# A two-stage graph network on one core: another order of the steps in the five engine queues of the first stage

**Profiler page.** One profiled execution on the slowest core, in us unless ns is written; L12 is line 12 of the kernel. 1 busy time (PEld: TensorE's weight loads), 2 busy tenths in 40 slices (PEclk: granted clock), 3 DMA queues, 4 the chain that ended last, 5 costly groups with the idle time before them and its releaser, 6 DMA issues. The chain is left out here.

```text
span 4022.9 us, 50869 instructions
## 1 busy us (share of the span) xinstructions
PE 2822.4 (70%) x11374; PEld 1908.1 (47%) x11374; DVE 2913.5 (72%) x9378; ACT 2000.7 (50%) x5100; POOL 2138.4 (53%) x1733
## 2 busy tenths in 40 slices
PE   5777777777776777777756888888888885444343
PEld 3444444444444444444424766666777664222221
DVE  6999998899988989899957788777777772111111
ACT  4655655565555555555625555555555552222221
POOL 5444434344433434343403666666666666888887
PEclk8888887888878888788866666666666665555555
DMA  6522222222222222222212333233333322333333
GB/s 232 201 97 85 84 83 78 82 90 82 84 75 82 87 72 82 89 82 79 70 57 56 62 68 61 60 60 60 60 60 60 60 37 19 31 31 31 31 31 29
DMA packets 232537, 289.46 MB, mean 72 GB/s; under 512 B 119233, under 2 KB 145656, under 8 KB 229158
## 3 DMA queue, kind: packets, MB, share of 16 engines
q1 hardware_dynamic: 147078, 198.64, 16.1%
q0 software_dynamic: 81536, 62.76, 11.1%
q10 hardware_dynamic: 3744, 26.36, 1.7%
HBM read 153.61 MB, written 135.74 MB: 72 GB/s over the span
## 5 line engine op out<-in xcount | busy, mean ns | idle before, releaser
L453 POOL DMA_INDIRECT room<-in_x_dram,room x392 | 412.5, 1052 | 415.2 <-issue 281.0
L553 POOL TENSOR_TENSOR room<-room,wb_row 128x1024 f32<-128x1024 f32 x98 | 195.0, 1990 | 757.4 <-DVE room L683 757.4
L961 PE MATMUL bank<-w_c,room 128*128 128x128 f32 x3136 | 525.8, 338 | 80.9 <-DVE room L732 80.9
L961 PEld LDWEIGHTS bank<-w_c,room 128*128 128x128 f32 x3136 | 506.8, 253 | 91.3 <-issue 91.3
L948 PE MATMUL bank<-room,w_g 128*128 128x512 f32 x784 | 455.0, 709 | 65.3 <-ACT room L858 64.5
L866 ACT ACTIVATE room<-bank,z_bias 128x512 f32<-128x512 f32 x392 | 246.2, 679 | 420.4 <-PE bank L948 420.4
L936 PE MATMUL bank<-ident,room 128*128 128x128 f32 x784 | 156.6, 333 | 328.3 <-ACT room L850 328.3
L1131 POOL DMA_INDIRECT agg<-room x196 | 311.6, 1590 | 67.1 <-issue 58.9
L1519 PE MATMUL bank<-room 128*128 128x64 f32 (+1 forms) x1568 | 344.4, 392 | 0.0
L1153 POOL DMA_INDIRECT out_dram<-room x196 | 307.6, 1569 | 66.6 <-issue 58.9
L936 PEld LDWEIGHTS bank<-ident,room 128*128 128x128 f32 x784 | 104.2, 166 | 476.3 <-ACT room L850 389.0
(11 more groups left out here) (193 smaller groups left out, 6618.1 us busy)
## 6 DMA issues: line engine op xcount, KB each, us to landing
room<-in_x_pairs_dram SPq DMA_DIRECT2D x98, 512.0 KB, 4.1
out_dram<-room SPq DMA_DIRECT2D x98, 512.0 KB, 2.9
agg<-zeros ACTq DMA_DIRECT2D x25, 1024.0 KB
room<-in_dst_row_dram SPq DMA_DIRECT2D x49, 256.5 KB
room<-in_attrT_dram SPq DMA_DIRECT2D x49, 256.0 KB
xd_dram<-room SPq DMA_DIRECT2D x49, 256.0 KB, 3.1
q_dram<-room SPq DMA_DIRECT2D x49, 256.0 KB, 3.5
room<-q_dram SPq DMA_DIRECT2D x49, 256.0 KB
```

Source lines behind the costliest of these rows:

```text
L453: pool.indirect_dma_start(to, None, dram, bass.IndirectOffsetOnAxis(ap=index, axis=0), bounds_check=last_row, oob_is_err=False).then_inc(s ...
L961: last = pe.matmul(tiles(D_O)[:, j], d_rz[:, e * H2 + h, j * P:(j + 1) * P], w2_c[:, h], start=(h == 0), stop=(h == H2 - 1))
```

**Starting point.**

| What | Before |
|---|---|
| Median of 3 runs (lowest, highest) | 4022.55 us (4019.82, 4023.67) |
| The profiled execution: time, span | 4024.72 us, 4022.9 us |
| DVE busy, whole span | 2913.5 us (72%) |
| PE busy, whole span | 2822.4 us (70%) |
| ACT, POOL busy, whole span | 2000.7 us (50%), 2138.4 us (53%) |
| Granted TensorE clock, mean over the span | 0.714 of full speed |

**Task.**

```python
# x: (100000, 128) f32; 25,000 edges, dst sorted
h = relu(layernorm(x))
# attention over the edges ("f" steps: forward pass over groups of 512 edges)
k, q, v = h @ Wk, h @ Wq, edge_attr_128 @ Wv
e = exp(logits(k[src], q[dst]) - segment_max[dst]); den = segment_sum(e, dst)
he = segment_sum(v * e / den[dst], dst)                # zero for nodes without an edge
beta = sigmoid(concat(he, h, he - h) @ W_beta)
u = layernorm(beta * h + (1 - beta) * he) * g + b
x1 = x + layernorm(relu(u @ W_ff1) @ W_ff2 + u_before_ff)   # residual of the gated sum
# second layer: gather, filter, segment_sum over the same edges, two small products
out = x1 + ssp(agg @ w_o1 + b_o1) @ w_o2 + b_o2
```

**Change tried.** The lists given to `walk` are reordered in all five queues, and some lags change. POOL: the products of a block one tick later, the base sum at lag 3 instead of 2, the eight gathers of a group in one tick. DVE: `d_result` goes from the head to the fourth place, `d_clipped` is split (its four `bn_stats` become `d_stats_of_v`), and `d_residual(1)` moves behind `d_shift` and `d_clipped`. ACT: `f_keys` at lag 5 instead of 6. SP: stores and spills ahead of loads, with other lags. No instruction is added or removed.

```diff
@@ -502,8 +502,8 @@
                     sp.dma_start(node_rows(out, at), d_out[:, k]).then_inc(d_stored[k], 16)
 
 
-                walk(sp, GROUPS, [(EACH, 0, d_load), (SPARSE, 1, f_load), (SPARSE, 5, f_spill_rows), (SPARSE, 11, f_spill_q),
-                                  (EACH, 6, d_store)], (1, 2 * T), ROUND)
+                walk(sp, GROUPS, [(SPARSE, 12, f_spill_q), (EACH, 7, d_store), (SPARSE, 4, f_spill_rows), (SPARSE, 1, f_load),
+                                  (EACH, 0, d_load)], (1, 2 * T), ROUND)
                 nodes_stored(sp)
 
             @block.gpsimd
@@ -560,8 +560,8 @@
                     pool.tensor_tensor(d_xc[:, k].rearrange("p (q t d) -> p q t d", q=PAIRS, t=2), by_node(d_x[:, k]), c_b_pairs, ALU.add)\
                         .then_inc(d_xc_done, 1)
 
-                walk(pool, GROUPS, [(EACH, 2, d_base), (SPARSE, 1, f_gathers((0, 1, 2, 3))), (SPARSE, 2, f_gathers((4, 5, 6, 7))),
-                                    (EACH, 0, d_products)], (1, 5), ROUND)
+                walk(pool, GROUPS, [(EACH, 1, d_products), (EACH, 3, d_base), (SPARSE, 1, f_gathers((0, 1, 2, 3))),
+                                    (SPARSE, 1, f_gathers((4, 5, 6, 7)))], (1, 5), ROUND)
 
             @block.vector
             def _(dve):
@@ -681,6 +681,10 @@
                     dve.wait_ge(d_xbn_done, a.done())
                     after(dve, d_un_done, a.done(2))
                     dve.tensor_tensor(by_pair(d_v[:, s]), by_pair(d_x[:, k]), stat_of_pairs(d_xbn[:, s], 1), ALU.max).then_inc(d_v_done, 1)
+
+                def d_stats_of_v(a):
+
+                    s, k = a.slot(2), a.slot(U)
                     dve.wait_ge(d_v_done, a.done())
                     for q in range(PAIRS):
                         last = dve.bn_stats(d_vbn[:, s, q * 6:(q + 1) * 6], d_v[:, s, q * 2 * D:(q + 1) * 2 * D])
@@ -754,11 +758,11 @@
                                                         d_xc[:, k, j * D:(j + 1) * D], ALU.mult, ALU.add)
                     last.then_inc(d_out_done, 1)
 
-                walk(dve, GROUPS, [(EACH, 5, d_result), (SPARSE, 9, f_sums), (SPARSE, 8, f_divisors), (SPARSE, 7, f_flags),
-                                   (EACH, 1, d_dots), (SPARSE, 7, f_maxima), (SPARSE, 6, f_products), (EACH, 3, d_residual(0)),
-                                   (EACH, 1, d_gates), (EACH, 0, d_stats), (EACH, 3, d_residual(1)), (EACH, 1, d_shift),
-                                   (SPARSE, 7, f_denominators), (SPARSE, 4, f_shift), (EACH, 0, d_clipped), (EACH, 3, d_stats_of_y),
-                                   (SPARSE, 3, f_stats)], (1, 5, 2 * T), ROUND)
+                walk(dve, GROUPS, [(SPARSE, 9, f_sums), (EACH, 1, d_dots), (SPARSE, 7, f_flags), (EACH, 5, d_result),
+                                   (SPARSE, 7, f_maxima), (SPARSE, 6, f_products), (EACH, 3, d_residual(0)), (EACH, 1, d_gates),
+                                   (EACH, 0, d_stats), (SPARSE, 8, f_divisors), (EACH, 1, d_shift), (EACH, 0, d_clipped),
+                                   (SPARSE, 7, f_denominators), (SPARSE, 4, f_shift), (EACH, 3, d_residual(1)),
+                                   (EACH, 0, d_stats_of_v), (EACH, 3, d_stats_of_y), (SPARSE, 3, f_stats)], (1, 5, 2 * T), ROUND)
 
             @block.scalar
             def _(act):
@@ -876,10 +880,10 @@
                     after(act, d_out_done, a.done(U))
                     act.activation(d_rstdy[:, a.slot(U)], d_lny[:, s], ACT.Exp, scale=-0.5).then_inc(d_rstdy_done, 1)
 
-                walk(act, GROUPS, [(EACH, 0, zero_piece), (SPARSE, 6, f_keys), (EACH, 2, d_transposed(0)), (EACH, 1, d_exps),
-                                   (SPARSE, 7, f_exps), (SPARSE, 5, f_relus), (SPARSE, 4, f_roots), (EACH, 2, d_hidden(0)),
-                                   (EACH, 1, d_roots_of_u), (EACH, 2, d_transposed(1)), (EACH, 0, d_roots), (EACH, 2, d_hidden(1)),
-                                   (EACH, 1, d_normed), (SPARSE, 4, f_normed), (SPARSE, 7, f_reciprocals), (EACH, 3, d_roots_of_y)], (1,), ROUND)
+                walk(act, GROUPS, [(EACH, 0, zero_piece), (EACH, 1, d_exps), (EACH, 2, d_transposed(0)), (SPARSE, 7, f_exps),
+                                   (SPARSE, 4, f_roots), (SPARSE, 5, f_relus), (EACH, 1, d_roots_of_u), (EACH, 2, d_transposed(1)),
+                                   (EACH, 2, d_hidden(0)), (EACH, 0, d_roots), (SPARSE, 4, f_normed), (EACH, 2, d_hidden(1)),
+                                   (EACH, 1, d_normed), (SPARSE, 5, f_keys), (SPARSE, 7, f_reciprocals), (EACH, 3, d_roots_of_y)], (1,), ROUND)
 
             @block.tensor
             def _(pe):
@@ -963,9 +967,9 @@
                         last.then_inc(d_o_done[e], 1)
                     return step
 
-                walk(pe, GROUPS, [(EACH, 2, d_transposes(0)), (EACH, 3, d_down(0)), (EACH, 2, d_up(0)), (SPARSE, 6, f_logits),
-                                  (SPARSE, 5, f_transposes), (EACH, 2, d_transposes(1)), (EACH, 3, d_down(1)), (SPARSE, 8, f_spreads),
-                                  (EACH, 2, d_up(1)), (SPARSE, 5, f_products)], (1, 5), ROUND)
+                walk(pe, GROUPS, [(EACH, 3, d_down(0)), (SPARSE, 5, f_transposes), (EACH, 2, d_transposes(0)), (EACH, 2, d_up(0)),
+                                  (EACH, 3, d_down(1)), (EACH, 2, d_transposes(1)), (SPARSE, 8, f_spreads), (EACH, 2, d_up(1)),
+                                  (SPARSE, 5, f_products), (SPARSE, 6, f_logits)], (1, 5), ROUND)
 
 
         nc.clear_and_free_semaphores(signals)
```

**Effect.** The edit saved 3.9% of the run time.

| What | Before | After |
|---|---|---|
| Median (lowest, highest), 4 runs each | 4021.19 us (4016.55, 4023.67) | 3863.94 us (3855.69, 3879.3) |
| Ratio, 95% interval | | 0.9614 (0.9591 to 0.9636) |
| The profiled execution: time, span | 4024.72 us, 4022.9 us | 3879.3 us, 3877.6 us |
| DVE busy, whole span | 2913.5 us (72%) | 2810.1 us (72%) |
| Granted TensorE clock, mean over the span | 0.714 | 0.731 |

The kernel is 157 us faster (4021.19 - 3863.94). The two memsets of DVE that open the second stage date the end of the first: the timeline of the kernel before has

What follows compares the result with a forecast made beforehand. DVE was taken to bound the first stage. Terms of 1.2 + 0.9 = 2.1 us a tick over 98 ticks gave 205 us, less a quarter 150 us: 3870 us predicted, range 3815 to 3955.

Steps and rivals of the forecast that it cites:

- What bounds the kernel: First stage: DVE is busy 455 of 500 us; only its remaining idle time and its slowed instructions can be won.
- The wait for the second down-projection: DVE before `d_residual(1)`: waits 103.8 us in 86 ticks, 1.2 us a tick, which the new order wins.
- The result beside the base sum: DVE's eight result instructions: 3.94 us beside POOL's base sum, 2.19 alone; 1.4 us a tick lost, 0.9 won back.
- The reduction by a quarter: Taken off the 205 us for PE's clock, 0.82 and perhaps lower, and a longer drain, leaving 150 us.
- the idle time at the loop's turns: DVE in front of L753: a part of 25 us, counted within the 2.1 us a tick at best.
- The way to a slower kernel: Behind `d_clipped`: POOL's additions shut out `f_denominators` and `f_shift` 4.4 us a tick, time about 4250 us; chance of slower 0.07.

**Why the prediction was right.**

**What bounds the kernel.** The forecast said that DVE bounds the first stage and only its idle time and its slowed instructions can be won. Right: the first stage shrank by 155.4 us, of 157 us in all, without an instruction less, and moving steps in VectorE's list alone made the kernel 129 us faster, while the four other lists alone made it 53 us slower. The main cause of the outcome is VectorE's new order: its result instructions no longer run beside GpSimd's base sum (296.2 to 213.6 us busy), and its second residual has more work ahead of it while TensorE computes the down-projection that it needs (wait of 130.3 to 48.4 us). With that residual alone moved behind the clipping the wait fell to 38.9 us at a granted clock of 0.81 against 0.83, so it is the order and not TensorE's clock that takes the wait away.

**The wait for the second down-projection.** Said: 1.2 us a tick, all of it gone. Measured: 130.3 to 48.4 us, 0.84 us a tick over 98 ticks. The mechanism was right, the size 1.4 times what came back: 118 us were counted over 98 ticks, and 82 came.

**The result beside the base sum.** Said: VectorE's result instructions lose 1.4 us a tick beside GpSimd's base sum, and 0.9 of it would come back. Measured: 82.6 us, 0.84 us a tick. The size was right, the way to it was not: the 1.4 us came from the mean of 454 ns for one instruction against 274 ns, which is an eighth of the 2.19 us that eight of them span. But consecutive instructions overlap: where nothing disturbs them their mean is 340 ns and eight span 2.18 us. The busy time of the same group, which counts overlaps once, gave the loss properly: 263.7 us / 86 ticks = 3.07 us, less 2.19 = 0.88 us a tick. Nearly all of this came back, not two thirds of 1.4. That the term was right is luck in part: a loss read too large, times a share guessed too small.

**The two are one sum.** The forecast added them. The runs show that they lean on each other: with the result alone moved the instructions took 80 us less but the kernel only 43 us, since the wait for TensorE grew by 31 us; with the second residual alone moved both losses shrank (by 91 and 61 us), but the kernel gained 74 us, since a wait of 69.8 us for ScalarE's inverse root appeared before the shift. This third link was not in the forecast. The whole change takes care of it, with the inverse root ahead of the hidden layer on ScalarE; with this step of the changed kernel put behind the hidden layer's first half and the copy of the second half's transposes, the kernel took 4173.76 us and the wait was 367.5 us.

**The reduction by a quarter.** The forecast took 55 us off 205 for PE's clock and a longer drain. Neither happened: the granted clock rose from 0.83 to 0.88 between 200 and 1900 us, and from the last result instruction to the end of the stage it took 36.6 us before and 34.2 us after. What fell short was the wait, 36 us less than counted, with the result 6 us less, and the idle time at the loop's turns, which grew from 25.1 to 36.4 us where the forecast had hoped for a part of it. On the other side 16.4 us of DVE's busy time went that no term had. The 150 us lie so near the 157 by luck: the allowance for two things that did not happen covered others of the same size.

**The way to a slower kernel.** `f_denominators` and `f_shift`, with two operands in SBUF, could have been shut out by GpSimd's product and base sum right behind the clipping. They were not: VectorE starts first and GpSimd is the one that waits. The timeline of the changed kernel (L683 is the clipping, L646 the scan of `f_denominators`, L553 GpSimd's product, L736 the second residual):

```profile
1234.60 1.23 DVE L683 TENSOR_TENSOR room<-room 128x1024 f32<-128x1024 f32 x1
1235.74 1.27 DVE L646 TENSOR_TENSOR_SCAN room<-room 8x512 f32<-8x512 f32 x1
1236.11 2.69 POOL L553 TENSOR_TENSOR room<-room,wb_row 128x1024 f32<-128x1024 f32 x1 [1.57 <-DVE room L683]
1236.93 1.09 DVE L736 SCALAR_TENSOR_TENSOR room<-room,bank 128x128 f32<-128x128 f32 x4
```

The scan takes its usual 1.27 us; the product on GpSimd takes 2.69 us beside it instead of 1.99, over the stage 2200 ns in the mean instead of 1990, and GpSimd has the time.

**What stays open.** The four other lists are worth 28 us on top of VectorE's, and the shift's wait of 69.4 us is gone with them; but the inverse root's move was never tried alone on top of VectorE's full list, and most of that wait came back under other names (the wait for TensorE went from 24.5 to 48.4 us, the idle time at the loop's turns from 23.1 to 36.4). With three moves alone (the result, the second residual, and ScalarE's inverse root ahead of the hidden layer) 99 us were won. Between this and VectorE's full list (3919.29 and 3891.95 us) the traces show 16 us of DVE's busy time, a part of which goes with the clipping split from its statistics, and 18 us of idle time, with a wait of 37.5 us of `f_divisors` at its old place; neither step was tried alone.

**What to carry to other kernels.**

In a software pipeline over in-order queues, put between two steps that hand a buffer back and forth with another engine as much independent work as that engine's answer takes, and then look for the next link that this brings forward: a step of 0.7 us at the wrong place of another queue cost 310 us here. When an allowance is taken off a sum, say for each part what row it comes from, or the sum can be right for reasons that are not there. Read what a disturbed instruction loses from the busy time of the group over its number of ticks, not from the mean duration of one, since overlapping neighbours count twice in the latter. Place VectorE's operations with two SBUF operands away from GpSimd's operations that read SBUF, and fill the time beside these with operations that read one operand from PSUM, or only one at all.

**What the runs showed of the hardware.**

- VectorE and GpSimd shut each other out where GpSimd's product or base sum meets a VectorE operation with two operands from SBUF: eight result instructions took 3.94 us beside the base sum and 2.16 to 2.19 us alone, and in the changed kernel a 128x8 operation of 0.17 us (1855.31 us, L197) took 1.30 us and ended with the base sum. A VectorE operation with one operand in PSUM was not touched: the residual took 1.12 us beside GpSimd's product, and the product its usual 1.99. The Trainium skill, "SBUF — State Buffer", section "Who interferes with whom", says that a VectorE instruction with two SBUF inputs contends with a GpSimd instruction that reads SBUF and that the order of issue decides who blocks; the traces agree, in both directions (the result stretched by 1.75 us where GpSimd was first, GpSimd's product from 1.99 to 2.69 us where the scan was first).
- At each of 8 turns of the loop DVE stands idle with no releaser in the trace, for 3.1 us in the mean before (25.1 / 8) and 4.6 us after (36.4 / 8): 25.1 us in all before, 23.1 us with VectorE's list alone changed, 36.4 us with all lists changed, 43.2 us with only the other four. It depends on what the other engines' lists are, and the cause was not tested. The Trainium skill, "Runtime: NRT & Kernel Launch", section "Instruction fetch mechanics", says that a taken branch to a target outside the fetched pages waits for a fetch of its page; no run here shows whether this is that.
- An instruction of VectorE that follows one whose result it does not need starts 0.09 us before that one ends (the scan, or a 128x8 operation, behind the clipping in the changed kernel), one that reads what the other wrote starts 0.03 us after its end (the clipping's statistics, before). The means are of 93 and 98 ticks; the two pairs also differ in operation and shape.
- GpSimd's indirect gathers took 1318 ns in the mean in the changed kernel and 1051 ns before; 46 of the 392 took 2.1 to 3.0 us, with VectorE's result and the scan behind it (L632) beside them. Before, gathers ran beside the result alone at their usual length (52 of them, 1.04 us in the mean), so the cause is open. What it cost was not tested; DVE's waits for GpSimd in the stage were 2.1 us before and 6.9 us after, and as long, 6.9, with the four other lists alone, where the gathers took 1.05 us.
